# The fourth projection group split straight from PSUM, with head outputs moved ahead of the next group

## What was changed

For the fourth group of each unit (`at == 3`) outside the first unit, ScalarE rounds PSUM straight to `qk`, and VectorE subtracts that from PSUM, after the accumulation in the same step, with a new semaphore `last_lo`. The copy to `praw` and GpSimd's subtraction of that group fall away. The bank is now free for the next group only when VectorE is done. In the step where the next unit's first group begins (step 7 of 8), the head outputs come ahead of the projection matmuls. Counts of `proj_lo` go from four to three for each unit.

```diff
--- before.py
+++ after.py
@@ -228,6 +228,7 @@
 
         proj_mm, proj_read, proj_hi, first_lo, proj_lo = (sem(n) for n in (
             "proj_mm", "proj_read", "proj_hi", "first_lo", "proj_lo"))
+        last_lo = sem("last_lo")
         score_mm, max_done, exp_done, rz_done, acc_done = (sem(n) for n in (
             "score_mm", "max_done", "exp_done", "rz_done", "acc_done"))
         sums_mm, sums_done = sem("sums_mm"), sem("sums_done")
@@ -422,11 +423,11 @@
                 nc.gpsimd.tensor_tensor(wol[:, :, :], woraw[:, :, :], f32(woh[:, :, :]),
                                         ALU.subtract).then_inc(wo_lo, 1)
 
-            def proj_split(n, par, at):
+            def proj_split(hi_count, par, at):
 
                 w, blk = ORDER[at] // 2, ORDER[at] % 2
                 cols = slice(blk * BANK, (blk + 1) * BANK)
-                pool.wait_ge(proj_hi, n + 1)
+                pool.wait_ge(proj_hi, hi_count)
                 nc.gpsimd.tensor_tensor(qk[:, par, 2 * w + 1, cols], praw[:, at % 2, :],
                                         f32(qk[:, par, 2 * w, cols]), ALU.subtract).then_inc(proj_lo, 1)
 
@@ -509,8 +510,8 @@
                     ahead, at, half = proj_at(t)
                     if first and t in HT_AT:
                         split_hT(*HT_AT[t])
-                    if half and not (last and ahead >= UNITS):
-                        proj_split(p * (4 * UNITS) + 4 * ahead + at, ahead % 2, at)
+                    if half and at < 3 and not (last and ahead >= UNITS):
+                        proj_split(p * (3 * UNITS) + 3 * ahead + at + 2, ahead % 2, at)
                     if first and t in CONV_AT:
                         for s in CONV_AT[t]:
                             convert(s)
@@ -588,20 +589,24 @@
                                      bias=modc[:, 2 * m, c, b:b + 1],
                                      scale=modc[:, 2 * m + 1, c, b:b + 1]).then_inc(hT_hi, 1)
 
-            def proj_out(n, par, at, bank=proj):
+            def proj_out(n, par, at, bank=proj, lo_count=None):
 
                 w, blk = ORDER[at] // 2, ORDER[at] % 2
+                hi = qk[:, par, 2 * w, blk * BANK:(blk + 1) * BANK]
+                scale = 1.0 if w else SCALE
                 act.wait_ge(proj_mm, n + 1)
 
+                if lo_count is not None and at == 3:
+                    nc.scalar.activation(hi, bank[:, :], ACT.Copy, scale=scale).then_inc(proj_read, 1)
+                    return
                 if not isinstance(n, int) or n >= 6:
-                    act.wait_ge(proj_lo, n - 5)
+
+                    act.wait_ge(proj_lo, lo_count)
                 elif n >= 2:
                     act.wait_ge(first_lo, n - 1)
-                nc.scalar.activation(praw[:, at % 2, :], bank[:, :], ACT.Copy, scale=1.0 if w else SCALE)\
-                  .then_inc(proj_read, 1)
+                nc.scalar.activation(praw[:, at % 2, :], bank[:, :], ACT.Copy, scale=scale).then_inc(proj_read, 1)
                 act.wait_ge(proj_read, n + 1)
-                nc.scalar.activation(qk[:, par, 2 * w, blk * BANK:(blk + 1) * BANK], praw[:, at % 2, :],
-                                     ACT.Copy).then_inc(proj_hi, 1)
+                nc.scalar.activation(hi, praw[:, at % 2, :], ACT.Copy).then_inc(proj_hi, 1)
 
             def hT_blocks(m, n):
                 for c in range(DC):
@@ -659,7 +664,7 @@
 
                 act.wait_ge(resid_done, t + 1)
                 if t == 0:
-                    act.wait_ge(proj_lo, PAIRS * 4 * UNITS - 4)
+                    act.wait_ge(proj_lo, PAIRS * 3 * UNITS - 3)
                 if t >= 2:
                     act.wait_ge(square_done, t - 1)
                 nc.scalar.activation(praw[:, t % 2, 0:D], x[:, t, :], ACT.Copy, scale=-1.0 / D,
@@ -698,7 +703,8 @@
                         wvT_hi(p)
                     ahead, at, half = proj_at(t)
                     if half and not (last and ahead >= UNITS):
-                        proj_out(p * (4 * UNITS) + 4 * ahead + at, ahead % 2, at)
+                        proj_out(p * (4 * UNITS) + 4 * ahead + at, ahead % 2, at,
+                                 lo_count=p * (3 * UNITS) + 3 * ahead - (2 if at == 2 else 3 + at))
                     if not first and t == T_EV:
                         wvT_hi(p)
                     if t == WO_AT:
@@ -971,17 +977,31 @@
                         if first and j == 0:
                             pe.wait_ge(first_lo, 3)
                         else:
-                            pe.wait_ge(proj_lo, p * (4 * UNITS) + 4 * j - 1)
+                            pe.wait_ge(proj_lo, p * (3 * UNITS) + 3 * j)
                     if qt == TB:
 
                         if first and j == 0:
                             pe.wait_ge(first_lo, 4)
                         else:
-                            pe.wait_ge(proj_lo, p * (4 * UNITS) + 4 * j)
+                            pe.wait_ge(last_lo, p * UNITS + j)
                     if not (first and t < 2):
 
                         pe.wait_ge(exp_done, p * STEPS + t - 1)
                     run_scores(t, j % 2, t % 2)
+                    def head_outputs():
+                        phase, ms = y_matmuls(t, last)
+                        if not (first and phase == 0):
+                            for m in ms:
+                                if phase and m == 0:
+
+                                    pe.wait_ge(wvo_lo, p * WVO + 2)
+                                if phase and m == 3:
+
+                                    pe.wait_ge(wvo_lo, p * WVO + 3)
+                                run_y(y_count(p, phase), m // YM, m % YM, 1 - phase)
+
+                    if at == half == 0:
+                        head_outputs()
                     if not (first and t == 0) and not (last and ahead >= UNITS):
                         if ahead >= UNITS and at == half == 0:
 
@@ -989,17 +1009,12 @@
                         if first and ahead == 2 and at == half == 0:
 
                             pe.wait_ge(hT_lo, NB * DC)
+                        if at == half == 0 and not (first and ahead == 1):
+
+                            pe.wait_ge(last_lo, p * UNITS + ahead - 1)
                         run_proj(p * (4 * UNITS) + 4 * ahead + at, ahead % UNITS, ORDER[at], half)
-                    phase, ms = y_matmuls(t, last)
-                    if not (first and phase == 0):
-                        for m in ms:
-                            if phase and m == 0:
-
-                                pe.wait_ge(wvo_lo, p * WVO + 2)
-                            if phase and m == 3:
-
-                                pe.wait_ge(wvo_lo, p * WVO + 3)
-                            run_y(y_count(p, phase), m // YM, m % YM, 1 - phase)
+                    if not at == half == 0:
+                        head_outputs()
                     if first and t in XNT_AT:
                         n, chunks = XNT_AT[t]
                         if n == 2:
@@ -1011,7 +1026,7 @@
                         gate_rows(GATE_AT.index(t))
                     if last and 0 <= t - YLAST1_AT < YM - 1:
                         run_y(y_count(PAIRS, 0), 1, t - YLAST1_AT, 1, ylast[1],
-                              (proj_read, PAIRS * 4 * UNITS))
+                              (last_lo, PAIRS * UNITS - 1))
                     if first and t in FFN_OF:
                         run_ffn_transposes(FFN_OF[t])
                     if qt == CSTEP + 1 and not (first and j == 0):
@@ -1232,6 +1247,15 @@
                 dve.wait_ge(exp_done, p * STEPS + t + 1)
                 nc.vector.reciprocal(rz[:, t % 4:t % 4 + 1], zsum[:, t % 4:t % 4 + 1]).then_inc(rz_done, 1)
 
+            def last_split(n, par):
+
+                w, blk = ORDER[3] // 2, ORDER[3] % 2
+                cols = slice(blk * BANK, (blk + 1) * BANK)
+                dve.wait_ge(proj_read, n + 1)
+                nc.vector.scalar_tensor_tensor(qk[:, par, 2 * w + 1, cols], proj[:, :], 1.0 if w else SCALE,
+                                               f32(qk[:, par, 2 * w, cols]), ALU.mult, ALU.subtract)\
+                  .then_inc(last_lo, 1)
+
             def statistics2(n):
 
                 dve.wait_ge(resid_done, (n + 1) * TB)
@@ -1269,6 +1293,9 @@
                         next(guard)
                     if not (first and t < 2):
                         run_acc(p, t - 2)
+                    ahead, at, half = proj_at(t)
+                    if half and at == 3 and not (last and ahead >= UNITS):
+                        last_split(p * (4 * UNITS) + 4 * ahead + at, ahead % 2)
                     if first and t == MOD_AT:
                         mod_out(1)
                     if not (first and t < 1):
```

## The computation

```python
h = layernorm(x) * (1 + ca) + sa            # x: 2 x 1024 x 256
q, k, v = split(h @ w_qkv)                  # 16 heads of 128
p = softmax(q @ k.T / sqrt(128))            # 1024 x 1024 for each head and batch
x = x + ga * ((p @ v) @ w_o)
h = layernorm(x) * (1 + cb) + sb
x = x + gb * down(silu(gate(h)) * up(h))    # 256 -> 704 -> 256
```

## Baseline

| what | value |
|---|---|
| time, median of 3 runs | 890.53 us (890.43 to 891.16) |
| profiled execution | 890.2 us, span 888.4 us |
| PE busy | 866.6 us, 98% |
| DVE busy | 760.6 us, 86% |
| ACT busy | 685.7 us, 77% |
| POOL busy | 558.0 us, 63% |
| granted TensorE clock | 9 (of 9) in all 40 slices, mean 1.0 |

### Its profile

How to read it: one execution, slowest core, us unless ns; L and a number is a source line. 1 busy time by engine, 2 the same in 40 slices (tenths; PEclk the granted TensorE clock), 3 DMA queues, 4 the chain that set the end, 5 groups by cost and what they waited for, 6 DMA issues and landing times. The chain is left out here.

```text
span 888.4 us, 14012 instructions
## 1 busy us (share of the span) xinstructions
PE 866.6 (98%) x4138; PEld 716.9 (81%) x4138; DVE 760.6 (86%) x1013; ACT 685.7 (77%) x1664; POOL 558.0 (63%) x474
## 2 busy tenths in 40 slices
PE   5999999999999999999999999999999999999998
PEld 4877888888888888888888888888888787778887
DVE  6799888988888988888898889898988999987755
ACT  4777888888888888888888888888888788843332
POOL 4964756766577657676757566755776594863222
PEclk9999999999999999999999999999999999999999
DMA  9110001000100000000100010001000000000001
GB/s 279 32 51 1 0 1 37 13 1 1 36 12 0 1 25 23 0 0 1 47 0 0 1 48 0 0 1 36 12 0 1 1 1 0 1 1 13 18 19 48
DMA packets 18584, 16.99 MB, mean 19 GB/s; under 512 B 3552, under 2 KB 17760, under 8 KB 18528
## 3 DMA queue, kind: packets, MB, share of 16 engines
q1 hardware_dynamic: 18528, 16.40, 6.0%
HBM read 14.30 MB, written 2.10 MB: 18 GB/s over the span
## 5 line engine op out<-in xcount | busy, mean ns | idle before, releaser
L864 PE MATMUL score<-qk 128*128 128x512 f32 x1536 | 401.1, 396 | 1.1 <-ACT prob L716 0.5
L1215 DVE TENSOR_REDUCE nmax<-score 128x1 f32<-128x1024 f32 x256 | 311.6, 1217 | 84.7 <-PE score L864 81.3
L864 PEld LDWEIGHTS score<-qk 128*128 128x128 f32 x1536 | 280.5, 188 | 60.8 <-ACT prob L716 6.3
L716 ACT ACTIVATE prob<-score,nmax 128x1024 f32<-128x1024 f32 x256 | 283.8, 1109 | 50.4 <-DVE nmax L1215 49.9
L1226 DVE SCALAR_TENSOR_TENSOR psumw<-prob,rz,psumw 128x1024 f32<-128x1024 f32 x224 | 311.7, 1392 | 0.2
L430 POOL TENSOR_TENSOR qk<-praw,qk 128x512 fp32r<-128x512 f32 x124 | 195.2, 1574 | 174.5 <-ACT qk L603 174.5
L443 POOL TENSOR_TENSOR attn<-attn,ysc 128x256 f32<-128x256 f32 x240 | 234.5, 980 | 64.5 <-ACT ysc L631 54.7
L600 ACT ACTIVATE praw<-proj 128x512 f32<-128x512 f32 x126 | 75.5, 600 | 59.0 <-PE proj L834 57.3
L631 ACT ACTIVATE ysc<-ybank,colsum 128x256 f32<-128x256 f32 x240 | 99.6, 468 | 10.5 <-POOL attn L443 8.2
L834 PE MATMUL proj<-hTh,wqkh 128*128 128x512 f32 x252 | 99.5, 395 | 2.2 <-DVE hTl L1154 2.2
L879 PE MATMUL ybank<-mvoh,hTh 128*128 128x512 f32 x248 | 97.2, 392 | 1.7 <-ACT ysc L631 1.1
(11 more groups left out here) (179 smaller groups left out, 1035.4 us busy)
## 6 DMA issues: line engine op xcount, KB each, us to landing
wraw<-in_L_attn_w_qkv SPq DMA_DIRECT2D x24, 256.0 KB, 3.0
woraw<-in_L_attn_w_o SPq DMA_DIRECT2D x8, 256.0 KB, 2.7
out<-attn SPq DMA_DIRECT2D x16, 128.0 KB, 1.7
x<-in_L_attn_x SPq DMA_DIRECT2D x3, 512.0 KB, 7.3
wdraw<-in_L_ffn_wq_down SPq DMA_DIRECT2D x1, 704.0 KB, 4.6
attn<-in_L_ffn_wq_gate SPq DMA_DIRECT2D x1, 640.0 KB, 8.9
attn<-in_L_ffn_wq_up SPq DMA_DIRECT2D x1, 640.0 KB, 6.1
prob<-in_L_wmod SPq DMA_DIRECT2D x1, 512.0 KB, 4.1
```

The source lines that it names most:

```text
L716: nc.scalar.activation(prob[:, t % 4, :], score[t % 2][:, :, :], ACT.Exp, bias=nmax[:, t % 4:t % 4 + 1], scale=1.0, accum_out=zsum[:, t % ...
L864: last = nc.tensor.matmul(score[buf][:, h, :], st[:, tile], mov[:, h * BANK:(h + 1) * BANK], start=n == 0, stop=n == 2)
L1215: nc.vector.tensor_reduce(nmax[:, t % 4:t % 4 + 1], score[t % 2][:, :, :], AX.XY, ALU.max, negate=True).then_inc(max_done, 1)
```

## Forecast, written ahead of the run

TensorE, busy 98%, was taken as the bound. Costs of 4.8, 1.5 and perhaps 1 us, against 2 us of relief, gave about 5 us slower, less a little for shared waits: 894.5 us, range 889.8 to 898.

## Measured

Slower: a run takes 0.81% more time than it did.

| kernel | median us | ratio to before, 95% interval |
|---|---|---|
| before | 890.52 | 1 |
| changed | 898.06 (897.25 to 898.68, 4 runs) | 1.0081 (1.0069 to 1.0093) |

The change costs 7.5 us. The profiled execution took 898.68 us with a span of 896.9 us, against 890.2 and 888.4 before, so the traces lie 8.5 us apart: the one before was 0.3 us under its median, the one after 0.6 us over.

What follows compares the result with a forecast made beforehand.

Steps and rivals of the forecast that it cites:

- Step 14, priced at 0.6 us per pair: VectorE also splits output weights here, so the projection at step 15 starts 0.6 us late; 8 times, 4.8 us.
- TensorE has no slack to give that back: After the late projection, TensorE, busy 98% of the span, cannot recover the 0.6 us.
- The other boundaries: Some 15 further unit boundaries, where the projection waits 0 to 0.15 us for the new split: 0.1 us each, 1.5 us.
- The boundary at step 7: Five head outputs ahead of the projection cover the new split, so nothing is lost, except in the first pair.
- the first pair: At the step 7 boundary the head outputs are missing in this pair, so perhaps 1 us is lost.
- Relief of GpSimd and ScalarE: Lighter GpSimd and ScalarE may return 2 us of the 6.3 us that TensorE waits for exponentials.
- waits might be shared: Subtracted from the net of about 5 us slower: a little, as the waits overlap.
- The strongest way to the other side: Earlier GpSimd accumulations free VectorE of contention, its accumulation before the split shortens, new waits vanish: about 888.5 us; no separate chance.

## Review

### Why the prediction was right in direction and low in size

**The main cause.** The added VectorE work at step 14 of each pair costs TensorE about 0.6 us per pair. VectorE already has a split of the output weights in that step and works without a gap until step 19. With the new split only 8 columns wide at that one step of each pair, the kernel took 894.6 us (0.36% above before, not 0.81%), so that step alone carries more than half of the 7.5 us, 4.4 by the medians and 5.0 of 8.5 in the traces. The rest lies at the turn from pair to pair (1.8 us) and in the first and last pair. In the changed kernel the loss appears as a wait of the next projection, 0.60 us in each of the six middle pairs. But the wait is the place where it shows, not what has to be cured. With the split moved ahead of the accumulation that wait was zero, and the kernel took 899.0 us all the same (8.0 more than the kernel before beside it). With only a 0.68 us maximum added to VectorE in the kernel before at the same 31 places, for which nothing waits, it took 898.6 us (7.2 more). In both kernels VectorE's accumulation of step 16 then starts 0.1 to 0.2 us behind GpSimd's split instead of 0.41 us ahead of it and takes 2.2 us instead of 1.28, and TensorE waits at step 19 and again two steps on, 0.7 to 0.8 us in each middle pair. That link is read from the rows, as no run took GpSimd's split of that step away.

**Step 14, priced at 0.6 us per pair: right.** The prediction put the end of the accumulation, the length of a split from PSUM and the new place of the projection side by side. The split took 0.69 us and the middle pairs lost 0.60 us each. The last pair was priced the same and lost 1.01 us there.

**"TensorE has no slack to give that back": right, but half of it.** The prediction looked at one chain only, from the new split to the next projection. That VectorE itself has 1.1 us of slack at the transposes of step 19, and loses more than that as soon as its accumulation of step 16 falls behind GpSimd's split, was not seen. In the changed kernel TensorE's wait at step 15 hides it: everything behind it moves by as much as VectorE, and the accumulation of step 16 starts 0.5 us ahead of GpSimd's split again and takes 1.27 us.

**The other boundaries, priced at 0.1 us each, 1.5 in all: too low at the turn from pair to pair.** The seven turns lost 1.8 us together; the boundaries at step 23 of the middle pairs nearly nothing. TensorE's wait for the split at step 31 shows as 0.12 to 0.22 us at a turn, but what sets the loss is another path: the split stands ahead of the maximum of the pair's last step, and ScalarE's last exponential comes later. ScalarE then pauses at the end of the loop. The kernel before and the changed one at the same turn (L631 and L636 scale head outputs, with the exponential ahead of them):
```profile
402.40 1.12 ACT L716 ACTIVATE prob<-score,nmax 128x1024 f32<-128x1024 f32 x1 [0.94 <-DVE nmax L1215]
...
403.41 0.19 ACT L716 ACTIVATION_READ_ACCUMULATOR prob<-score,nmax 128x1 f32 x1
...
405.18 0.84 ACT L631 ACTIVATE ysc<-ybank,colsum 128x256 f32<-128x256 f32 x2 [1.58 <-POOL attn L443]
```
```profile
404.16 0.68 DVE L1255 SCALAR_TENSOR_TENSOR qk<-proj,qk 128x512 fp32r<-128x512 f32 x1
...
404.83 1.20 DVE L1230 TENSOR_REDUCE nmax<-score 128x1 f32<-128x1024 f32 x1
...
406.06 1.12 ACT L722 ACTIVATE prob<-score,nmax 128x1024 f32<-128x1024 f32 x1 [1.84 <-DVE nmax L1230]
...
407.07 0.19 ACT L722 ACTIVATION_READ_ACCUMULATOR prob<-score,nmax 128x1 f32 x1
...
409.06 0.84 ACT L636 ACTIVATE ysc<-ybank,colsum 128x256 f32<-128x256 f32 x2 [1.80 <-issue]
...
410.44 0.19 PEld L840 LDWEIGHTS proj<-hTh,wqkh 128*128 128x128 f32 x1 [0.61 <-ACT praw L607]
```
The pause from the end of the exponential's last instruction to the scaling is 405.18 - 403.60 = 1.58 us before and 409.06 - 407.26 = 1.80 us after. In the five turns inside the loop it was 1.44 to 1.80 us in every kernel traced, with GpSimd light or loaded, though the row of before names GpSimd as the releaser. It is not there at the loop's entry and exit. So the late exponential is passed on to the first steps of the next pair, where the projection of step 1 waits for ScalarE's copy at 410.44. The traces tell this delay from the varying pause. In the changed kernel the last exponential starts 0.32 to 0.34 us later behind its scores than before, and with the change of the pause taken off, the five turns lose 0.27 to 0.37 us. With the split ahead of the accumulation it starts 0.53 to 0.57 us later and the turns lose 0.52 to 0.54. With the maximum added to the kernel before, where TensorE waits for no split at step 31, it starts 0.26 us later and the turns lose 0.20 to 0.27. At the entry of the loop, where there is no pause, 0.27 us of lateness cost nothing. The step of the prediction that fails here is the cost of 0.1 us for a wait at step 31: what is lost is the lateness of the exponential.

**"The boundary at step 7 has five head outputs and costs nothing": right in the middle pairs, wrong in the last.** There VectorE also works on the gates (L1198), and its accumulation stood behind a GpSimd addition:
```profile
711.23 0.68 DVE L1198 TENSOR_SCALAR wraw<-wraw 128x1024 f32<-128x1024 f32 x1
...
711.94 1.64 DVE L1241 SCALAR_TENSOR_TENSOR psumw<-prob,rz,psumw 128x1024 f32<-128x1024 f32 x1
...
713.51 0.68 DVE L1255 SCALAR_TENSOR_TENSOR qk<-proj,qk 128x512 fp32r<-128x512 f32 x1
...
714.24 0.19 PEld L840 LDWEIGHTS proj<-hTh,wqkh 128*128 128x128 f32 x1 [1.49 <-DVE qk L1255]
```
Step 7 takes 1.35 us more. In step 8 a part comes back; beside a kernel that leaves the split out, 0.9 us stay lost. No run took the work on the gates away. For the first pair the prediction put about 1 us at this boundary, as those head outputs are missing there; 0.1 us was lost. The first pair did lose 1.0 us in all, but at step 15, so the 1 us came out by luck and in another place.

**Relief of GpSimd and ScalarE, priced at 2 us of gain: somewhat less, and in another place.** With the new split left out and all the relief kept, the kernel was 1.5 us faster than before (889.5 against 891.0 us; 1.1 us in the traces, counted from the first scores, of which 0.4 is the shorter pause of ScalarE at the turns). TensorE's waits for exponentials, which the prediction meant to shorten, stayed at 6.2 us of 6.3, and the middle pairs gained nothing; the gain came half in the first pair and half in the last, 0.6 us each, and steps 16 to 24 of the middle pairs lost 0.5 us of it. In the last pair it came by contention: before, the accumulation of step 6 started 0.17 us behind the GpSimd split that the change removes and took 2.20 us; without that split it took 1.65 us, and TensorE's wait for ScalarE's scaling of head outputs at step 8 was 0.65 us instead of 1.20.

**The sum.** The prediction's costs, 4.8 + 1.5 + 1 for the first pair, are 7.3 us. The split's costs in the traces, the changed kernel against the one that leaves the split out, are 9.3 us, or 8.9 without the variation of ScalarE's pause. The turns were mis-sized (7 at 0.1 us, measured at 1.8), and so was the last pair, priced as any other at some 0.8 us and measured at 2.4: 0.9 around step 7, 1.0 at step 14 and 0.5 behind step 23. The boundary at step 23, measured at nearly nothing, and the first pair, 1.0 us in all where 1 us stood on top of the usual 0.6, gave part of it back. The prediction counted 2 us of relief, where the traces show 1.1, and took off a further 1.3 us because waits might be shared, for which the runs show nothing; so it forecast 4.0 us, and 7.5 were measured (8.3 in the traces from the first scores on).

**The strongest way to the other side**, a shorter accumulation for lack of contention with GpSimd that removes the waits, came at that one place of the last pair and not where it was needed: its mean went from 1392 ns to 1381 ns, and at the critical step 14 it was 1.28 us before and 1.27 after. The predicted 894.5 us was 3.6 us low, and the measured 898.06 us stands 0.06 us above the upper end of the range.

### What to carry to other kernels

When TensorE is full, look for the steps in which the helper engine has no gap either, and follow it to the next point where it would be waited for; here 0.68 us of work put there cost 0.6 to 0.8 us wherever it stood, and removing one wait only moved the loss. Work taken off engines that wait anyway paid for little of the work put on a nearly full one. Before an instruction is shifted by half a microsecond, look which instruction of the other vector engine it will then start behind.

### What the runs showed of the hardware

VectorE and GpSimd block each other by who starts first. The accumulation, with two inputs in SBUF, took 2.19 us when GpSimd's split (1.29 us) had started 0.19 us ahead, and ended 1.09 us after it; ahead of it the accumulation took 1.28 and GpSimd's split 2.02 us. In the kernel before, 125 accumulations started with GpSimd idle: 119 took 1.27 to 1.28 us, and the other six, which started in a gap of 0.08 us between two GpSimd additions, took 1.84, ending 1.08 us after the second addition. Of those that started behind GpSimd the longest took 2.42. Maxima took 1.2 us either way, and the new split, with one of its inputs in PSUM, 0.677 to 0.686 us in all 31 places. The Trainium skill, page "SBUF — State Buffer", section "SBUF: two separate sides", states that a VectorE instruction with two SBUF inputs and a GpSimd instruction that reads SBUF take one pair of ports for a whole instruction, whichever comes first; the traces here agree.

ScalarE paused 1.44 to 1.80 us at each of the five turns inside the loop, and the variation of the pause reached TensorE nearly whole: with the split left out, the five pauses were 0.00, 0.13, 0.06, 0.08 and 0.13 us shorter than before and the turns 0.00, 0.12, 0.02, 0.09 and 0.13 us. The Trainium skill, page "Runtime: NRT & Kernel Launch", section "Instruction fetch mechanics", says that a taken branch out of the present window of instructions has to fetch its target first; the pause only at the turns inside the loop fits that, but no run here tells fetching from another cost of the branch.
